# Cross-attention and routed experts on one core: x loaded per batch, copies shared, products reordered

**Profiler page.** How to read it: one execution, slowest core, us unless ns; L and a number is a source line. 1 busy time by engine, 2 the same in 40 slices (tenths; PEclk the granted TensorE clock), 3 DMA queues, 4 the chain that set the end, 5 groups by cost and what they waited for, 6 DMA issues and landing times.

```text
span 124.5 us, 2649 instructions
## 1 busy us (share of the span) xinstructions
PE 110.0 (88%) x832; PEld 98.7 (79%) x832; DVE 53.7 (43%) x238; ACT 52.0 (42%) x163; POOL 40.1 (32%) x81
## 2 busy tenths in 40 slices
PE   4999696999998888899999999999999999999400
PEld 4977474677765576799999999999999999999200
DVE  0533769799988969104941501513115021022200
ACT  4023791786666611471466143271452531711100
POOL 7610453276435565300000140410601405114660
PEclk9999999999999999999999999999999999999985
DMA  3799997999999999337999159492000101001110
GB/s 84 246 253 316 358 383 240 349 381 376 387 373 400 370 393 373 115 101 205 292 365 381 67 157 394 181 290 78 26 13 5 47 0 27 7 5 50 33 39 7
DMA packets 17814, 25.43 MB, mean 204 GB/s; under 512 B 1667, under 2 KB 15063, under 8 KB 17664
## 3 DMA queue, kind: packets, MB, share of 16 engines
q1 hardware_dynamic: 16368, 23.28, 56.3%
q0 software_dynamic: 1152, 1.85, 4.5%
q10 hardware_dynamic: 272, 0.01, 0.1%
HBM read 22.09 MB, written 3.31 MB: 204 GB/s over the span
## 4 chain that ended last, share of the span: by engine, by line
PE 75%; DMA 6%; issue 5%; DVE 4%; ACT 2%; SPq 2%; POOL 1%; POOLq 0%; DVEq 0%; ACTq 0%
PE pair L576 24%; PE bank L596 24%; PE bank L477 8%; DMA x_sb<-in_x_dram 6%; PE bank L455 3%; PE pair L455 3%; PE pair L435 3%; PE bank L624 3%; PE bank L467 2%; PE bank L559 1%; PE bank L499 1%; POOL out_dram L378 1%; SPq L231 1%; SPq L232 1%; DVE nmax L794 1%
## 5 line engine op out<-in xcount | busy, mean ns | idle before, releaser
L378 POOL DMA_INDIRECT out_dram<-res,rows x16 | 15.0, 941 | 53.8 <-DVE res L948 51.4
L596 PE MATMUL bank<-actT,w_sb 128*128 128x128 f32 (+1 forms) x256 | 32.4, 280 | 0.0
L576 PE MATMUL pair<-xsT,w_sb 128*128 128x128 f32 (+1 forms) x256 | 31.2, 280 | 0.5 <-DVE xsT L918 0.5
L576 PEld LDWEIGHTS pair<-xsT,w_sb 128*128 128x128 f32 x256 | 30.3, 191 | 0.8 <-issue 0.7
L596 PEld LDWEIGHTS bank<-actT,w_sb 128*128 128x128 f32 x256 | 30.7, 191 | 0.0
L735 ACT ACTIVATE actT<-pair,biasT 128x144 f32<-128x144 f32 x64 | 19.9, 378 | 12.6 <-PE pair L576 12.5
L745 ACT ACTIVATE yT<-bank,biasT 128x144 f32<-128x144 f32 x16 | 6.1, 380 | 26.5 <-PE bank L596 15.2
L948 DVE SCALAR_TENSOR_TENSOR res<-bank,slot_weight,rows 72x256 f32<-72x256 f32 x16 | 7.0, 476 | 21.4 <-PE bank L624 21.4
L938 DVE COPY xsT<-bank 128x288 f32<-128x288 f32 x7 | 3.2, 458 | 21.7 <-issue 20.4
L326 POOL DMA_INDIRECT token_table<-tok,pos_i x8 | 8.1, 1011 | 12.8 <-issue 10.4
L477 PE MATMUL bank<-ctx_sb,probsT 128*112 128x264 f32 x48 | 12.1, 388 | 0.0
(11 more groups left out here) (128 smaller groups left out, 137.1 us busy)
## 6 DMA issues: line engine op xcount, KB each, us to landing
w_sb<-in_L_ffn_w_dram SPq DMA_DIRECT2D x16, 1024.0 KB, 10.1
ctx_sb<-in_ctx_dram SPq DMA_DIRECT2D x8, 256.0 KB, 5.7
token_table<-rows SPq DMA_DIRECT2D x8, 146.2 KB, 4.3
rows<-token_table SPq DMA_DIRECT2D x8, 146.2 KB
ctx_sb<-in_ctx_dram SPq DMA_DIRECT2D x8, 128.0 KB, 6.4
x_sb<-in_x_dram SPq DMA_DIRECT2D x1, 672.0 KB, 7.5
out_dram<-res,rows POOLq DMA_INDIRECT x16, 2.6
x_sb<-in_x_dram SPq DMA_DIRECT2D x1, 224.0 KB, 2.7
```

Source lines behind the costliest of these rows:

```text
L378: pool.indirect_dma_start(out=out_rows, in_=res[:, slot, h, :], in_offset=None, out_offset=bass.IndirectOffsetOnAxis(ap=tile_rows[:, rows_ ...
L576: last = pe.matmul(hid_bank[k][:, at:at + n], w1_sb[:, slot, c, bass.ts(f, P)], xsT[:, j % 2, c, 0:n], start=(c == 0), stop=(c == DC - 1))
L596: last = pe.matmul(yT_bank[c][:, 0:n], w2_sb[:, slot, f, bass.ts(c, P)], actT[:, j % 2, f, 0:n], start=(f == 0), stop=(f == FC - 1))
```

**Starting point.**

- median of 3 runs: 126.75 us (126.1 to 127.9)
- the profiled execution's own time: 126.27 us
- its span: 124.5 us
- PE busy: 110.0 us (88%)
- DVE busy: 53.7 us (43%)
- ACT busy: 52.0 us (42%)
- POOL busy: 40.1 us (32%)
- granted TensorE clock, mean: 0.985

**Computes.**

```python
def _L0_xattn_ref(hidden_states, visual_hidden_state):
    scores = jnp.einsum('bld,bvd->blv', hidden_states, visual_hidden_state)
    probs = jax.nn.softmax(scores, axis=-1)
    return jnp.einsum('blv,bvd->bld', probs, visual_hidden_state)
...
    router_probs = jax.nn.softmax(x_flat @ gate_w, axis=-1)
    expert_idx = jnp.argmax(router_probs, axis=-1)
    expert_w = jnp.take_along_axis(router_probs, expert_idx[:, None], axis=1)[:, 0]
    for e in range(NUM_EXPERTS):
        h = jax.nn.gelu(x_flat @ w1[e] + b1[e], approximate=False)
        y = h @ w2[e] + b2[e]
        sel = expert_idx == e
        out = out + jnp.where(sel, expert_w, 0.0)[:, None] * y
...
x = x + _L0_xattn_ref(_layernorm(x, axis=-1), ctx_1024)
x = x + _L0_ffn_ref(_layernorm(x, axis=-1), gate_w, w1, b1, w2, b2)
```

**Patch.** x is loaded in eight transfers, each ahead of its batch's context; the first P context rows of batches 0 and 1 go to ScalarE's queue. Statistics and inverse deviations are taken for one batch at a time. For batches 0 to 2 VectorE copies the second half of the transposed context and the transposed x. Filler products (`keep_busy`) become fewer, `value(0)` and `turn(3)` move ahead of the loop, `rank` moves behind `turn`, the one-hot products of early batches move, and VectorE's order is changed at the last batch.

```diff
@@ sync
-            sp.dma_start(x_sb[:, 0:2, :], x_v[:, 0:2, :]).then_inc(x_head, 16)
             for b in range(B):
-                sp.dma_start(ctx_sb[:, b, 0:2, 0:D], pairs[:, b]).then_inc(ctx_loaded[b], 16)
-                sp.dma_start(ctx_sb[:, b, 2, 0:D], firsts[:, b]).then_inc(ctx_loaded[b], 16)
-                if b == 1:
-                    sp.dma_start(x_sb[:, 2:B, :], x_v[:, 2:B, :]).then_inc(x_tail, 16)
+                sp.dma_start(x_sb[:, b, :], x[b]).then_inc(x_loaded[b], 16)
+                sp.dma_start(ctx_sb[:, b, 0:2, 0:D], ctx_pairs(b)).then_inc(ctx_loaded[b], 16)
+                if b >= EARLY:
+                    sp.dma_start(ctx_sb[:, b, 2, 0:D], ctx_in[b, 0:P, :]).then_inc(ctx_loaded[b], 16)
@@ gpsimd
-            inverse_std1(6, 8)
+            inverse_std1(4)
+            inverse_std1(5)
             for b in range(B):
                 count(b)
+                if b + 6 < B:
+                    inverse_std1(b + 6)
                 inverse_std2(b)
                 store(b)
@@ tensor
-            keep_busy(6)
 
             turn(0)
-            keep_busy(6)
+            keep_busy(3)
             score(0)
             turn(1)
-            keep_busy(9)
+            keep_busy(5)
             score(1)
+            turn_probs(0)
             turn(2)
-            for b in range(B - 1):
+            value(0)
+            turn(3)
+            for b in range(1, B - 1):
                 turn_probs(b)
-                if 1 <= b < B - 1:
-                    score(b + 1)
-                if b >= 1:
-                    rank(b - 1)
+                score(b + 1)
                 if b + 3 < B:
                     turn(b + 3)
+                rank(b - 1)
                 value(b)
+                if b == B - 3:
+                    first_tile(0)
 
             pe.wait_ge(bias_loaded, 32)
-            pe.wait_ge(ctxT_ready, 2 * B)
             pe.transpose(biasT_ps, bias_rows[:], ident[0:NE * (FC + DC), 0:NE * (FC + DC)]).then_inc(bias_turned, 1)
-            first_tile(0)
+            first_tile(1)
             turn_probs(B - 1)
+            first_tile(2)
             rank(B - 2)
-            first_tile(1)
             value(B - 1)
-            for b in range(2, B - 4):
+            for b in range(3, B - 3):
                 first_tile(b)
-            first_tile(B - 4)
             rank(B - 1)
@@ scalar
+            for b in range(EARLY):
+                sc.dma_start(ctx_sb[:, b, 2, 0:D], ctx_in[b, 0:P, :]).then_inc(ctx_loaded[b], 16)
...
-                for c in range(DC):
+                for c in range(1 if b < SHARED else DC):
...
             ctx_back(1)
-            xn_back(1)
             exps(0)
+            probs_back(0)
+            exps(1)
             ctx_back(2)
-            xn_back(2)
-            for b in range(B):
+            for b in range(1, B):
                 probs_back(b)
+                if b == 1:
+                    ctx_back(3)
+                    xn_back(3)
...
@@ vector
+            def statistics(b):
+                dve.wait_ge(x_loaded[b], 16)
...
+            def ctx_back(b):
+                dve.wait_ge(ctx_turned, b + 1)
+                if b >= 2:
+                    dve.wait_ge(scored, b - 1)
+                for c in range(1, DC):
+                    dve.tensor_copy(ctxT[:, b % 2, c, 0:V], ctxT_ps[:, c * COLS:c * COLS + V]).then_inc(ctxT_ready, 1)
+                dve.wait_ge(xn_turned, b + 1)
+                dve.tensor_copy(xnT[:, b % 2, :, 0:L], xnT_ps.rearrange("p (c l) -> p c l", l=L)).then_inc(xnT_ready, 1)
...
-            dve.wait_ge(x_head, 16)
-            statistics(0, 1)
-            statistics(1, 2)
+            statistics(0)
+            statistics(1)
             normalise(0)
-            dve.wait_ge(xn_turned, 1)
-            dve.tensor_copy(xnT[:, 0, :, 0:L], xnT_ps.rearrange("p (c l) -> p c l", l=L)).then_inc(xnT_ready, 1)
+            ctx_back(0)
             dve.wait_ge(gate_mean, 1)
             centre_gate(0)
             normalise(1)
             centre_gate(1)
-            dve.wait_ge(x_tail, 16)
-            statistics(2, 4)
+            statistics(2)
             score_max(0)
+            ctx_back(1)
             normalise(2)
+            statistics(3)
             reciprocal_sum(0)
             score_max(1)
             normalise(3)
-            statistics(4, 6)
-            normalise(4)
-            statistics(6, 8)
+            ctx_back(2)
+            statistics(4)
             for b in range(B):
                 residual(b)
+                if b == B - 1:
+                    deviation(b)
                 choose(b)
                 if b + 1 < B:
                     reciprocal_sum(b + 1)
                 if b + 2 < B:
                     score_max(b + 2)
-                deviation(b)
-                if b >= 1:
+                if b == 0:
+                    normalise(4)
+                    statistics(5)
+                if b + 6 < B:
+                    statistics(b + 6)
+                if b < B - 1:
+                    deviation(b)
+                if 1 <= b < B - 1:
                     normalise2(b - 1)
                     first_slots(b - 1)
+                if b == B - 1:
+                    normalise2(b)
                 place(b)
                 if b + 5 < B:
                     normalise(b + 5)
+                if b == B - 2:
+                    first_slots(b)
+                    normalise2(b)
             first_slots(B - 1)
-            normalise2(B - 1)
```

More of the change, by code:

```diff
@@ L40, in xattn_moe @@
     CLEAR = TILE // 16
+    EARLY, SHARED = 2, 3
     LG, VG = L + NE, V + NE
@@ L88, in xattn_moe @@
         std1 = sb("std1", [L, B])
-        power = sb("power", [L, B])
+        power = sb("power", [L, 1])
         xn = sb("xn", [L, 2, D])
@@ L165, in xattn_moe @@
         xsT_ps = bank[3][:, 0:DC * TILE]
-        x_head, x_tail = sem("x_head"), sem("x_tail")
+        x_loaded = [sem(f"x_loaded{b}") for b in range(B)]
         ctx_loaded = [sem(f"ctx_loaded{b}") for b in range(B)]
@@ L208, in xattn_moe, with ctx_pairs @@
         block = stack.enter_context(nc.Block())
+        def ctx_pairs(b):
+            return ctx_in[b, FIRST:V, :].rearrange("(p t) d -> p t d", t=2)
         def rank_ps(b):
@@ L225, in _ @@
         def _(sp):
-            x_v = x.rearrange("b l d -> l b d")
-            pairs = ctx_in[:, FIRST:V, :].rearrange("b (p t) d -> p b t d", t=2)
-            firsts = ctx_in[:, 0:P, :].rearrange("b p d -> p b d")
-            sp.dma_start(x_sb[:, 0:2, :], x_v[:, 0:2, :]).then_inc(x_head, 16)
             for b in range(B):
-                sp.dma_start(ctx_sb[:, b, 0:2, 0:D], pairs[:, b]).then_inc(ctx_loaded[b], 16)
-                sp.dma_start(ctx_sb[:, b, 2, 0:D], firsts[:, b]).then_inc(ctx_loaded[b], 16)
-                if b == 1:
-                    sp.dma_start(x_sb[:, 2:B, :], x_v[:, 2:B, :]).then_inc(x_tail, 16)
+                sp.dma_start(x_sb[:, b, :], x[b]).then_inc(x_loaded[b], 16)
+                sp.dma_start(ctx_sb[:, b, 0:2, 0:D], ctx_pairs(b)).then_inc(ctx_loaded[b], 16)
+                if b >= EARLY:
+                    sp.dma_start(ctx_sb[:, b, 2, 0:D], ctx_in[b, 0:P, :]).then_inc(ctx_loaded[b], 16)
             sp.wait_ge(clear_made, 3)
@@ L291, in _, with inverse_std1 @@
             pool.memset(rows[:, 0:CLEAR, LSUM:TOKEN], 1.0).then_inc(clear_made, 1)
[L293 to L298, removed]
+            def inverse_std1(b):
+                pool.wait_ge(xn_var, b + 1)
+                pool.tensor_tensor(rstd1[:, b:b + 1], var1[:, b:b + 1], power[:], ALU.pow).then_inc(xn_rstd, 1)
+                pool.wait_ge(xn_rstd, b + 1)
+                pool.tensor_tensor(std1[:, b:b + 1], var1[:, b:b + 1], rstd1[:, b:b + 1], ALU.mult).then_inc(std_ready, 1)
             def inverse_std2(b):
                 pool.wait_ge(x2_var, b + 1)
-                pool.tensor_tensor(tok[:, b, RSTD:RSTD + 1], var2[:], power[:, 0:1], ALU.pow).then_inc(x2_rstd, 1)
+                pool.tensor_tensor(tok[:, b, RSTD:RSTD + 1], var2[:], power[:], ALU.pow).then_inc(x2_rstd, 1)
             def count(b):
@@ L332, in _ @@
             pool.wait_ge(power_set, 1)
-            inverse_std1(0, 1)
-            inverse_std1(1, 2)
+            inverse_std1(0)
+            inverse_std1(1)
             pool.memset(before[:], 1.0).then_inc(before_one, 1)
@@ L339, in _ @@
             pool.memset(ones16[:], 1.0).then_inc(pool_consts, 1)
-            inverse_std1(2, 4)
+            inverse_std1(2)
             pool.iota(expert_iota[:], [[1, NE]], base=0, channel_multiplier=0,
@@ L348, in _ @@
                       ).then_inc(pool_consts, 1)
-            inverse_std1(4, 6)
+            inverse_std1(3)
             pool.memset(zeros[:], 0.0).then_inc(pool_consts, 1)
@@ L718, in _ @@
                     xn_back(b + 3)
-                if b >= 1:
-                    weigh(b - 1)
+                weigh(b - 1)
                 if b == B - 2:
@@ L771, in _ @@
         def _(dve):
[L772 to L780, removed]
```

(9 more changed lines are left out.)

**After the run.** The edit cost 2.0% of the run time.

| | before | after |
|---|---|---|
| median, measured side by side | 127.33 us (4 executions) | 129.50 us (4) |
| the same on another chip | 127.01 us (19) | 129.10 us (5) |
| the profiled execution's own time | 126.27 us | 129.61 us |
| its span | 124.5 us | 127.9 us |
| PE busy | 110.0 us | 112.7 us |

The kernel became slower: the ratio is 1.0203 with a 95% interval of 1.0111 to 1.0296, and 1.0128 (1.0067 to 1.0188) on the other chip. Executions of one and the same kernel differ by up to 4 us here; medians are over all of them, while ratios leave out those more than 1.5% above the fastest of their kernel.

The account below looks back on a forecast made before the run. Only the attention stretch, up to the first expert product near 51 us, was taken to change: 2, 1.8 and 0.4 us saved (4.2 us), 0.7 us given back, net 3.5 us off 126.75, so 123.2 us, range 121.0 to 125.4.

Parts of the forecast that it names:

- all work behind the first expert product: TensorE work after about 51 us, taken as unchanged, so every microsecond saved ahead of it counts at the end.
- TensorE's waits ahead of the first and the seventh rank: Idle 1.18 and 1.02 us in the attention stretch; other products put there were to hide most, 1.8 us saved.
- strongest way to the other side: Less filler lowers TensorE's clock; 8 us of matmuls between 5 and 15 us double, ending near 129.5 us; slower: 0.04.
- x batch by batch: Front: VectorE's first maximum no longer waits about 3.2 us behind statistics needing x; 2 us counted, shared copies and shorter filler included.
- The ranks and VectorE: Attention loop: 1.8 us gained by hiding TensorE's waits ahead of two ranks, 0.7 us given back by VectorE.
- VectorE's longer loop: Mid loop, VectorE busy 4.61 of 5 us takes over copies and statistics of batches 5 to 7; 0.7 us given back.
- The last batch: End of attention: the last batch no longer waits behind the sixth batch's 0.40 us normalisation; 0.4 us saved.

**Why the prediction was wrong.**

The forecast was 3.5 us less (123.2 us); measured were 129.50 us, 2.2 us above the kernel before beside it (127.33 us).

**The main cause: the clock in the tail.** In the kernel after TensorE idles 2.00 us ahead of the eighth and last rank; the granted clock goes to 0.50 near 48 us and comes back only past 54 us. Under it the 32 products of the first expert tile take 5.70 instead of 4.16 us, and the last one-hot products 0.96 us a batch instead of 0.49. With 14 idle transposes in the hole the clock stayed at 1.00 and the median was 126.58 us, against 129.38 us without: 2.8 us. The traces give the same size: from the end of the last values to the end of the 32 products it is 9.03 us before, 12.53 us after, and 9.83 and 9.93 us with the hole filled, so 2.6 to 2.7 of the 3.5 us lost there are the clock's. With the change's tail alone, on the kernel before, the products again took 5.71 us and the kernel 129.39 us. The Trainium skill, page "TensorE: Matmul & The Clock Gate", Part 1, says that the lower level is the default and that activity lifts it; by that rule too little work lets it fall back, and the trace agrees: 0.32 us busy in 46 to 48 us, then 0.50.

**Where the hole comes from.** From the end of the last values to the last rank it is 1.49 us in the kernel before, and the one-hot products of three early batches, 0.49 us each, fill it. In the kernel after it is 2.98 us, with the products of two batches. So 0.49 us of the hole are the products that were moved ahead of the values, and 1.5 us are VectorE's new order. VectorE starts the last sum with x 0.68 us after the values instead of 0.09, because the normalisation of the batch before now stands ahead of it and waits for GpSimd. Then it works out the last batch's deviation ahead of the choice of its experts, for which the last rank waits: from the sum to the choice's first operation it is 1.30 us instead of 0.40. Timelines of before and after:

```profile
46.29 0.48 DVE L809 SCALAR_TENSOR_TENSOR tok<-bank,prob_rec,x_sb 112x256 f32<-112x256 f32 x1 [0.85 <-PE bank L477]
...
46.69 0.21 DVE L835 SCALAR_TENSOR_TENSOR logit<-bank,prob_rec,x_logit 112x8 f32<-112x8 f32 x1
...
47.69 0.18 PE L488 MATMUL bank<-chosen,before 112*112 112x8 f16 x1
```

```profile
45.05 0.41 DVE L844 TENSOR_SCALAR x2n<-tok 112x256 f32<-112x256 f32 x1 [0.32 <-POOL tok L305]
...
45.38 0.48 DVE L827 SCALAR_TENSOR_TENSOR tok<-bank,prob_rec,x_sb 112x256 f32<-112x256 f32 x1
...
46.52 1.00 POOL L328 DMA_INDIRECT token_table<-tok,pos_i  x1 [1.38 <-DVE tok L827]
...
46.68 0.23 DVE L853 SCALAR_TENSOR_TENSOR logit<-bank,prob_rec,x_logit 112x8 f32<-112x8 f32 x1
...
47.55 0.60 POOL L305 TENSOR_TENSOR tok<-var,power 112x1 f32<-112x1 f32 x1
...
47.68 0.18 PE L493 MATMUL bank<-chosen,before 112*112 112x8 f16 x1 [2.00 <-issue]
...
48.19 0.41 DVE L844 TENSOR_SCALAR x2n<-tok 112x256 f32<-112x256 f32 x1 [0.46 <-POOL tok L305]
```

The last rank starts at 47.68 us, in the kernel before at 47.69: the lead of 1.50 us that the values still had is gone there. With the deviation alone put back behind the choice the stretch was 2.12 us in one trace. No run moved the one-hot products alone, so their 0.49 us are read from the traces and not shown by a run.

**The step that failed.** The prediction took all work behind the first expert product as left alone by the change, and so every microsecond saved ahead of it as saved at the end. It looked at TensorE's waits ahead of the first and the seventh rank only, where other products were to hide them, and at the last batch only for 0.4 us of gain. It never asked what TensorE has left to do ahead of the eighth rank. The runs show a wait of 2.00 us there, and 2.6 to 2.7 us lost to the clock in the work behind it.

It did name a fall of the clock as its strongest way to the other side, with 129.5 us and a chance of 0.04, but placed it between 5 and 15 us, at the removed fillers. That its time is the measured one is luck: 8 us of products that take twice as long would put 8 us on the 123.2 us if nothing hid them, and in the profile of after the four score products of that stretch took 1.52 us, at the full level, while the loss was there. A fall in the front does exist: in the second profile of the same kernel these products took 2.73 us, and the last values ended 1.5 us later. It came on top of the fall in the tail.

**x batch by batch: about right.** The 3.2 us in which the first maximum waited behind x are gone. It starts 2.35 us earlier, although the first scores start 0.87 us later: batch 1's x lands at 6.2 us and the first normalisation stands behind it, which was foreseen. The first values end 1.84 us earlier, against 2 us counted for the front.

**The ranks and VectorE: no gain where 1.1 us were counted.** Products that hide TensorE's waits ahead of two ranks were to give 1.8 us, and VectorE's longer loop was to take 0.7 us back. The waits of 1.18 and 1.02 us did become none and 0.32 us, but TensorE's lead fell from 1.84 us at batch 0's values to 0.88 us at batch 4's and came to 1.50 us at the last. In the kernel before the chain of work in the loop is TensorE's own, about 4 us a batch; in the kernel after it runs through VectorE from 18.98 to 28.51 us. TensorE's hidden waits thus gave way to waits for VectorE; what each of the two terms is worth was not measured apart. VectorE's three context copies took 0.54 to 0.55 us each, where 0.43 us was taken over from ScalarE. With the statistics of batch 5 moved to where VectorE waited 1.07 us, the last values came 0.4 us earlier in one trace. At the last values 3.1 us were forecast in all, and 1.50 us came.

**The last batch: 0.4 us forecast, 0.75 us lost.** The 0.40 us normalisation that the last batch no longer waits behind was not removed but put ahead of the last sum with x. Both inputs of the last one-hot products are ready 0.75 us ahead of the kernel before, of a lead of 1.50 us at the values. Part of the loss is GpSimd's: it works out the last inverse deviation (47.55 us) only behind the store of the batch before, 1.00 us. From the last values to the first expert product it is 4.87 us in the kernel before, 5.67 to 5.78 us in six traces with the hole filled, and 5.06 us in two with the stores put later as well; the medians did not show this gain.

**What is left once the clock is held.** With the hole filled the kernel came out at 0.982 and 0.998 of the kernel before; the medians are 126.65 against 127.73 us and 126.58 against 127.77 us, 0.9% both times, instead of the 2.8% forecast. The sum was too high even without the clock, by VectorE's loop and by the last batch, which both give back what the front wins.

**What to carry to other kernels.**

Before changing an order near the end of a stage, add up for each wait of TensorE what it still has to do until the engine that it waits for is done. A hole opens from both sides: by work that is moved forward (0.49 us here), and by the other engine coming later (1.5 us here). Then look at what runs right behind, since the price of a fallen clock is paid there. A hole that can't be closed with useful work can be filled with idle products (14 of them gave 2.8 us here), but fillers that lie ahead of the work that others wait for take their own time (1.10 and 1.52 us for six of them here). Hiding a wait of one engine gains nothing where another then sets the pace, as VectorE did here from 19 to 28 us (busy 4.76 of 5 us in mid loop).

**What the runs showed of the hardware.**

One and the same kernel (the kernel after with 14 idle transposes in the hole) took 125.12 and 128.20 us in its two profiled executions, and two things make up the difference. The first is the front's clock: the same four score products took 1.52 us in one and 2.73 us in the other, and the last values ended 1.9 us apart. Timelines of the quicker and the slower one:

```profile
8.04 1.52 PE L460 MATMUL bank<-ctxT,xnT 128*120 128x383 f32 x4 [0.40 <-DVE ctxT L890]
```

```profile
8.70 2.73 PE L460 MATMUL bank<-ctxT,xnT 128*120 128x383 f32 x4
```

The granted clock in the profile's windows reads 1.00 there in both, so in the first microseconds the durations tell the level and the clock's row does not; in the profile of the kernel with the last batch's deviation put back behind its choice, the same products took 2.78 us and the row read 0.50. Of the ten profiled executions with the change's fewer fillers in the front, five had these products at 2.40 to 2.78 us; of the four with the fillers of the kernel before, none (1.52 to 1.55 us). So few do not show that the fillers decide it. The Trainium skill, page "TensorE: Matmul & The Clock Gate", Part 1, says that the moment of the change differs from one execution to the next, and the traces agree.

The second is the last scatter: it landed 2.3 us after its issue in the one and 3.7 us in the other (queue's table, issues of the last scatter alone: output and inputs, queue, operation, count, median us to landing).

```profile
out_dram<-res,rows POOLq DMA_INDIRECT x1, 2.3
```

```profile
out_dram<-res,rows POOLq DMA_INDIRECT x1, 3.7
```

Over all fourteen profiled executions it was either 2.3 to 2.4 us (five, among them the kernel before) or 3.4 to 4.2 us (nine, among them the kernel after). Since one kernel shows both, the 1.3 us by which the profiles of before and after differ at their ends need not be the change's; the kernel after showed the longer landing in both of its profiles. What decides it stays open.
